# First feed-forward, block 0: normalised rows, key scores and choice of experts made inside layer 0's attention and handed over in SBUF

## The chip, the cores and the metric

One core of one Trainium2 chip runs the whole program in one launch. The metric is the device time of that launch in microseconds (us). The engines are TensorE (PE, matrix products and transposes), VectorE (DVE), ScalarE (ACT), GpSimd (POOL) and SyncE (SP), which issues nearly all transfers. Each has an instruction stream of its own, and they meet at semaphores only.

## The reference

Two layers on x, 2 x 2048 tokens of width 512, which the kernel treats as 4096 rows. Each layer is a cross attention on a context of 154 tokens and then a feed-forward, both with residual and with a normalisation of the rows ahead (layer 1's attention also normalises its output). All is float32. Layer 0's feed-forward is the stage that the change concerns:

```python
q = (hidden_states @ Wq).reshape(b, t, 2, H, RET // 2)      # H = 4, RET = 128
sim = jnp.einsum('btphn,hkpn->pbthk', q, keys)              # 64 keys on each of 2 sides
sc, ix = jax.lax.top_k(sim, KPH)                            # 8 best of each side
all_sc = (sx[..., :, None] + sy[..., None, :]).reshape(b, t, H, KPH * KPH)
scores, pk = jax.lax.top_k(all_sc, KPH)                     # 8 best of 64 pairs
idx = jnp.take_along_axis(all_ix, pk, axis=-1)              # of 2048 experts
w = jnp.einsum('btd,bthkd->bthk', hidden_states, down_embed[idx])
w = jax.nn.silu(w) * jax.nn.softmax(scores, axis=-1)
experts_states = jnp.einsum('bthk,bthkd->btd', w, up_embed[idx])
mlp = jax.nn.silu(hidden_states @ Wg + bg) * (hidden_states @ Wu + bu) @ Wd + bd
return mlp + experts_states
```

## The kernel before

Four stages run one after another: `attention(0)`, `ffn0`, `attention(1)`, `ffn1`. Between them lie clean-up of semaphores and a barrier, and the rows travel through DRAM (`scratch_x`). Every stage works on 8 blocks of 512 rows, a block being 4 tiles of 128. Products of float32 keep their precision by splitting each operand into a high and a low part; `split_product` (line 170) issues three matmuls for each. ACT makes the high part by a cast and DVE the low part by a subtraction, so that each operand that PE reads passes both engines.

**attention(0).** A block has 16 units (slots k = 0 to 15), one for each of 4 groups of heads and 4 tiles. In a slot PE makes the scores of unit u + 2 (line 736), turns the exponentials of unit u (746), weighs the values of unit u - 1 (768), does the `fills` of the slot, and turns the tail of unit u (756), for which `pv_done` of unit u - 1, DVE's `normalise`, must be there. DVE does in the same slot `top(u + 2)` (line 1030), `normalise(u - 1)` (1037, 1039), row statistics and the drains of the fills. ACT copies what was turned (868), makes exponentials (863) and drains. The fills are products and transposes of the neighbouring blocks (`xt` turned rows, `q`, `ot`, `out`), which share two accumulation banks in the order of the list `order`; a bank is taken when the fill two places back has been drained. Blocks 2, 5, 6 and 7 carry a further 16 fills each (`PHASES`), which mix the weights of the second feed-forward; its mixing matrices are made by POOL until about 535 us. ACT's square root for the next block's rows (line 798) stands in slot 2 of each block and needs another table than the exponential. Ahead of the blocks the product of Wq and the keys, `fold`, is made and written to DRAM.

**ffn0.** The stage loads rows, `fold` and biases, and then for block 0: `layernorm` (DVE), 16 transposes (line 1326), `high_row`/`low_row` into `xnT_s[0]`, scores against `fold_s` in 48 matmuls, copied by ACT over the rows (`keep_scores`, line 1458). Then come 32 units in each block. The first 16 are gated: products with Wg and Wu (`first` and `up`, 24 matmuls), SiLU on ACT, `hidden` on DVE; the last 16 are the 2048 experts in dense form (`first`, 12 matmuls), multiplied by `shares`. Two units later `second` adds the unit to the output (12 matmuls). `shares` holds the weight of each expert for each token. It comes from `sel`, the choice (`choose`, four parts for each tile, all on DVE but one exponential), turned by PE (line 1347) into `selT`; from that DVE makes `slot_s` and `spread` in 32 chunks (lines 1664 to 1673), PE multiplies them (line 1356), and DVE adds them up (`keep_shares`, line 1678). Two buffers serve the chunks in turn. A plan of unit numbers says where the next block's normalisation, transposes, scores and choice stand:

```python
FIRST, BODY, LAST = (8, 9, 13, 14, 1), (2, 4, 9, 12, 1), None
chunks_at = lambda u, own: [c for c in range(CHUNKS) if u == (9 + c * 7 // CHUNKS if own else c // 2)]
```

Blocks 1 to 6 run by `BODY`: two chunks in each of units 0 to 15, the next block's statistics in unit 2, transposes in 4 to 7, scores in 9 to 12, parts of the choice from 12 on. Block 0 runs by `FIRST` and has `own` set: it makes its own choice in units 0 to 7, two parts a unit, its chunks in units 9 to 15, four or five a unit, and block 1's rows from unit 8 on. Block 0 also splits the raw weights: each unit's are loaded into `w1` and `w2`, made high by ACT (1466, 1472) and low by DVE (1554 for Wg and Wu, 1559 for Wd), stored to DRAM, and read back already split in blocks 1 to 7. SP issues raw loads, stores and loads in the order of the units.

Of the kernel before, what the change touches and what calls it, by code (L numbers as in the profile page):

```python
# [23 lines left out]
P = 128  # L24
# [29 lines left out]
STAGES = 11  # L54
LOW = -3.0e38
# [171 lines left out]


# [20 lines left out]

ROWS_AT = (0, 1)  # L250
# [20 lines left out]
def attention(nc, a, s, layer, x_in, x_out):  # L271
# [15 lines left out]

    def fills(b, k):
        return [(kind, b + off, i) for kind, off, i in FILLS[layer].get(k, []) if 0 <= b + off < BLOCKS] + phase_fills(b, k)
# [15 lines left out]
    with ExitStack() as ctx:  # L305
        sem = make_sem(nc, pre)
        sb = lambda name, shape, dt=F32: ctx.enter_context(nc.sbuf_tensor(f"{pre}_{name}", shape, dt))
        ident = sb("ident", [P, P])
# [20 lines left out]
        row = sb("row", [P, D])  # L329
# [24 lines left out]
        else:  # L354
# [9 lines left out]
            ctx_k, ctx_r = sb("ctx_k", [P, CT])[:, :], sb("ctx_r", [P, DC * BATCH * REM])[:, :]  # L364
            vm, vr = [sb(f"vm{i}", [P, VM])[:, :] for i in range(2)], sb("vr", [P, VM])[:, :]
            kz_next = sb("kz_next", [P, KZ])[:, :]
# [4 lines left out]
            bk, bv = sb("bk", [P, FT]), sb("bv", [P, D])  # L371

            half_mask, half_bias = sb("half_mask", [P, 2]), sb("half_bias", [P, FT, 2])
            keyz, fold = sb("keyz", [P, RH, P]), sb("fold", [P, 2, DC, D], F32R)
            wq = sb("wq", [P, DC, D])
# [39 lines left out]
        emptied = {"up": ("fu_copied", FI), "down": ("fu_copied", FI), "exp": ("fu_low", FI), "con": ("fu_low", FI),  # L415
# [4 lines left out]
        with nc.Block() as block:  # L420
            @block.sync
            def _(sp):
# [161 lines left out]
                for b in range(BLOCKS):  # L584
                    if not layer and b in PHASE_OF:
                        begin(PHASE_OF[b])
                    for k in range(SLOTS + 1):
# [9 lines left out]
                        if b == BLOCKS // BATCH - 1 and k in again_at:  # L597
                            again(b, again_at[k])
                        for kind, _, i in phase_fills(b, k):
                            step(kind, i)  # L600
# [13 lines left out]
            def _(pe):  # L614
# [84 lines left out]

                def mix_in(kind, j):  # L700
# [20 lines left out]
                does = {"up": lambda b, j: mix_in("up", j), "exp": lambda b, j: mix_in("exp", j),  # L721
# [71 lines left out]
            def _(act):  # L793
# [23 lines left out]
                def drain(kind, b, i):  # L817
                    bank = bank_of((kind, b, i))
                    if kind in PHASES:
# [34 lines left out]
                    elif layer:  # L854
                        act.wait_ge(z["out"], b * TILES + i + 1)
                        act.wait_ge(z["stored"], b * 16)
                        act.copy(y[:, i, :], bank[:, :]).then_inc(z["y_copied"], 1)

# [40 lines left out]
                for b in range(BLOCKS + 1):  # L899
                    more = b + 1 < BLOCKS  # L900
                    for k in range(SLOTS):
# [12 lines left out]
                        if more and k in (AT + 3, AT + 4):  # L914
                            rows_normalised(b + 1, range(2 * (k - AT - 3), 2 * (k - AT - 2)))
                        for what in fills(b, k):
                            drain(*what)
                        if u < ALL:
                            copy_tail(u)
# [4 lines left out]
            def _(dve):  # L924
                own = Count(z["dve_step"])
# [1083 lines left out]
```

## Time and profile before

| | |
|---|---|
| three runs | 4516.7, 4515.91, 4528.85 us; median 4516.7 |
| profiled execution | 4521.79 us, span 4520.0 us |
| busy | PE 4265.7, weight loads 3471.3, DVE 2215.8, ACT 1541.0, POOL 446.9 us |
| mean granted TensorE clock | 0.971 of full speed |
| attention 0, last matmul ends | about 734.8 us |
| feed-forward 0, block 0 | first product 769.9 us, block 1's first product 1085.2 us |

Stages are best read as windows of time: length, busy time of each engine, and the clock granted to PE, where 1.00 is its upper level (2.4 GHz) all through and 0.50 the lower one (1.2 GHz). A matmul's duration includes some overlap with the next one, so starts that follow each other give its real price: 12 matmuls of 512 columns take 2.72 us at full clock.

### The profile page before, as it was taken

The page shows a single profiled execution, that of the slowest core. Times are in us where ns is not written, and L with a number is a line of the kernel's source. Part 1 is how long each engine was busy: PE and PEld are TensorE (multiplying, and loading weights), DVE is VectorE, ACT ScalarE, POOL GpSimd, SP SyncE. Part 2 cuts the span into 40 slices and gives each one's busy share as a digit, 9 for nine tenths or more (in the row PEclk, how much of TensorE's full clock was granted, in tenths as well). Part 3 has the DMA queues.
Part 4 walks back from the last instruction along what each step waited for, and adds up shares of the span by engine and source line. Part 5 has one row for each costly group of instructions (what it writes and reads, how often), then busy time and mean ns, then how long its engine had stood idle before and what let it go on. Part 6 is the DMA issues. An engine that isn't in the chain of part 4 may idle for free. (4 is left out here: it accounts for less than half of the span.)

```text
span 4520.0 us, 59503 instructions
## 1 busy us (share of the span) xinstructions
PE 4265.7 (94%) x21688; PEld 3471.3 (77%) x21688; DVE 2215.8 (49%) x5599; ACT 1541.0 (34%) x3175; POOL 446.9 (10%) x494
## 2 busy tenths in 40 slices
PE   6999997889999999999999999799999997999999
PEld 4767765668888888888888887577777775888887
DVE  3434434778666666666666663334444432222222
ACT  4555553313121212122121211344454441332332
POOL 8888600000000000000000000000000000000000
PEclk8999999889999999999999999899999998999999
DMA  6576746537464554645454554300110005001000
GB/s 210 142 204 151 222 142 232 215 119 268 163 202 175 187 191 156 210 153 201 159 200 158 200 186 146 132 15 29 32 37 30 28 20 214 28 28 56 28 28 37
DMA packets 189371, 602.49 MB, mean 133 GB/s; under 512 B 27960, under 2 KB 40456, under 8 KB 161084
## 3 DMA queue, kind: packets, MB, share of 16 engines
q1 hardware_dynamic: 175164, 548.75, 35.0%
q0 software_dynamic: 13952, 50.34, 4.8%
q8 instruction: 160, 2.62, 0.2%
q14 instruction: 95, 0.78, 0.0%
HBM read 488.85 MB, written 109.20 MB: 132 GB/s over the span
## 5 line engine op out<-in xcount | busy, mean ns | idle before, releaser
L170 PE MATMUL ff_work<-ff_xnT_s,ff_w_s 128*128 128x512 f32 x4608 | 1098.9, 392 | 1.1 <-ACT ff_xn L1458 0.7
L170 PEld LDWEIGHTS ff_work<-ff_xnT_s,ff_w_s 128*128 128x128 f32 x4608 | 871.5, 189 | 183.5 <-issue 1.3
L170 PE MATMUL ff_acc<-ff_w_s,ff_hid_s 128*128 128x512 f32 x3072 | 764.2, 398 | 0.0
L170 PEld LDWEIGHTS ff_acc<-ff_w_s,ff_hid_s 128*128 128x128 f32 x3072 | 575.1, 191 | 117.9
L1564 DVE TENSOR_TENSOR ff_hid_s<-ff_hid,ff_hid_s 128x512 fp32r<-128x512 f32 x256 | 176.8, 691 | 614.0 <-ACT ff_hid_s L1476 612.9
L170 PE MATMUL ff_acc<-ff_wcon,ff_room 128*128 128x512 f32 x1536 | 368.6, 390 | 0.0
L170 PE MATMUL ff_work<-ff_room,ff_wexp 128*128 128x512 f32 x1536 | 366.4, 389 | 1.6 <-DVE ff_room L1922 1.6
L1503 ACT ACTIVATE ff_silu<-ff_work,ff_bg 128x512 f32<-128x512 f32 x128 | 88.3, 690 | 771.6 <-PE ff_work L170 771.5
L768 PE MATMUL at_mixed<-at_v,at_ptS 128*128 128x66 f32 (+5 forms) x2560 | 327.7, 276 | 16.6 <-ACT at_ptS L877 16.6
L1030 DVE TENSOR_REDUCE at_mx<-at_score 128x4 f32<-128x616 f32 x256 | 202.9, 793 | 285.5 <-PE at_score L736 284.2
L768 PEld LDWEIGHTS at_mixed<-at_v,at_ptS 128*128 128x128 f32 (+1 forms) x2560 | 321.2, 199 | 21.8 <-ACT at_ptS L877 21.8
L170 PEld LDWEIGHTS ff_work<-ff_room,ff_wexp 128*128 128x128 f32 x1536 | 288.2, 188 | 61.7 <-issue 1.9
L1932 DVE TENSOR_TENSOR ff_room<-ff_act,ff_room 128x512 fp32r<-128x512 f32 x128 | 88.7, 693 | 499.5 <-ACT ff_room L1899 499.5
L170 PEld LDWEIGHTS ff_acc<-ff_wcon,ff_room 128*128 128x128 f32 x1536 | 287.7, 188 | 59.5
L863 ACT ACTIVATE at_probs<-at_score,at_mx 128x154 f32<-128x154 f32 x1024 | 315.6, 397 | 28.4 <-DVE at_mx L1030 24.9
L170 PE MATMUL at_acc<-at_xnT_s,at_wq_s 128*128 128x512 f32 x1152 | 285.0, 398 | 11.5 <-DVE at_oT_s L997 11.5
L170 PEld LDWEIGHTS at_acc<-at_xnT_s,at_wq_s 128*128 128x128 f32 x1152 | 210.4, 188 | 56.4 <-issue 14.6
L1503 ACT ACTIVATE ff_silu<-ff_work 128x512 f32<-128x512 f32 x128 | 76.6, 598 | 504.1 <-PE ff_work L170 504.1
L1894 ACT ACTIVATE ff_act<-ff_work,ff_bh 128x512 f32<-128x512 f32 x128 | 88.4, 690 | 445.8 <-PE ff_work L170 445.7
L868 ACT COPY at_ptS<-at_pt 128x512 f32<-128x512 f32 x256 | 150.3, 587 | 187.8 <-PE at_pt L746 187.3
L736 PE MATMUL at_score<-at_kz,at_qT 64*128 64x154 f32 (+1 forms) x1536 | 209.0, 378 | 0.0
L135 POOL MEMSET at_ident<- 128x128 f32 x2 | 0.4, 205 | 2085.9 <-POOLq L1961 2085.6
(192 smaller groups left out, 5448.9 us busy)
## 6 DMA issues: line engine op xcount, KB each, us to landing
ff_w_s<-scratch_w1s SPq DMA_DIRECT2D x112, 1024.0 KB, 4.8
ff_w_s<-scratch_w2s SPq DMA_DIRECT2D x224, 512.0 KB, 3.7
ff_w_s<-scratch_w1s SPq DMA_DIRECT2D x112, 512.0 KB, 4.1
at_bw<-in_up_w POOLq DMA_DIRECT2D x44, 512.0 KB, 5.5
at_bw<-in_down_w POOLq DMA_DIRECT2D x44, 512.0 KB, 6.0
ff_xin<-scratch_x SPq DMA_DIRECT2D x17, 1024.0 KB, 6.3
scratch_w1s<-ff_w_s SPq DMA_DIRECT2D x16, 1024.0 KB, 4.9
scratch_w2s<-ff_w_s SPq DMA_DIRECT2D x32, 512.0 KB, 5.6
```

The costliest lines, as they stand in the source:

```text
L135: pool.memset(ident[:, :], 0.0).then_inc(step, 1)
L170: last = pe.matmul(out, lhsT(x), rhs(y), start=start and k == 0, stop=stop and k == 2)
L736: last = pe.matmul(score[u % 2][:, r, spot * CTX:(spot + PAIR[layer]) * CTX], qT[rows, f, t * P:(t + 1) * P], kz[rows, f, :, :], start=Tru ...
L768: last = pe.matmul(sums[:, j * VW:(j + heads) * VW], ptS[u % 2][0:n, k, :], v[0:n, FIRST_OF[k]:FIRST_OF[k] + heads, g, :], start=k == 1, s ...
L863: act.activation(probs[u % 3][:, j, :], score[u % 2][:, r, spot * CTX:(spot + 1) * CTX], ACT.Exp, bias=mx[:, u % 2, 2 * r + spot:2 * r + s ...
L868: act.copy(ptS[u % 2][:, 0:GH, :], pt[:, :].rearrange("p (j k) -> p j k", j=GH)).then_inc(z["pt_copied"], 1)
L1030: dve.tensor_reduce(mx[:, u % 2, :].rearrange("p (r q) -> p r q", r=2), sc, AX.X, ALU.max, negate=True).then_inc(z["top_ready"], 1)
L1503: act.activation(silu[u % 2][:, :], work[at["first", u] % 4][:, :], ACT.Silu, bias=bias).then_inc(z["silu_done"], 1)
L1564: dve.tensor_tensor(hid_s[u % 4][:, 1, :], hid[u % 2][:, :], hid_s[u % 4][:, 0, :].bitcast(F32), ALU.subtract).then_inc(z["hid_ready"], 1)
L1894: act.activation(act_out[i % 2][:, :], work.buf(i)[:, :], ACT.Gelu, bias=bh[:, i:i + 1]).then_inc(work.free(i), 1)
L1932: dve.tensor_tensor(h[:, 1, :], act_out[i % 2][:, :], h[:, 0, :].bitcast(F32), ALU.subtract).then_inc(z["hid_ready"], 1)
```

## The change

The block of ffn0 that had a start of its own now gets it from attention(0), which can make it since block 0's output rows are ready when its block 1 is under way:

- block 1, slot 12: SP loads block 0's finished rows into a new tile `rows0`;
- block 2: DVE makes the statistics in slots 5 and 6, ACT the square root in slot 8, DVE the shift in slot 9, ACT normalises a tile in each of slots 10 to 13;
- blocks 3 and 4: fills `nt` (transposes into the shared tile `xnT`) and `ns` (scores, from `fold`, which is still in SBUF, copied over `rows0`), one in each of eight slots;
- block 6: one of the 16 parts of the choice at the end of each slot, ACT's exponential for it in the slot after;
- block 7, slot 1: fill `nc` turns the choice into the shared tile `selT`.

In ffn0 the prologue falls away, semaphores are raised at once for what is already done, `FIRST` is gone, and block 0 runs by `BODY` with two chunks a unit, its raw weights as before. The order at the start on SP: raw weights of unit 0, bg and bu, the other raw weights of units 0 and 1, rows of block 1, `fold`, bd. To make room in SBUF, tiles that attention(0) only uses early share storage with the two tiles that outlive it.

```diff
+FIRST_LOAD = (1, 12)
+FIRST_ROWS = {(2, 5): ("stats", (0, 1)), (2, 6): ("stats", (2, 3)), (2, 8): ("std", ()), (2, 9): ("shift", ()),
+              **{(2, 10 + i): ("rows", (i,)) for i in range(TILES)}}
+FIRST_FILLS = {(3, 3): ("nt", 0), (3, 5): ("nt", 1), (3, 7): ("nt", 2), (3, 12): ("nt", 3),
+               (4, 1): ("ns", 0), (4, 3): ("ns", 1), (4, 7): ("ns", 2), (4, 12): ("ns", 3), (7, 1): ("nc", 0)}
+FIRST_CHOICE = {(6, n): PARTS[n] for n in range(len(PARTS))}
...
     def fills(b, k):
-        return [(kind, b + off, i) for kind, off, i in FILLS[layer].get(k, []) if 0 <= b + off < BLOCKS] + phase_fills(b, k)
+        usual = [(kind, b + off, i) for kind, off, i in FILLS[layer].get(k, []) if 0 <= b + off < BLOCKS]
+        return usual + first_fills(b, k) + phase_fills(b, k)
...
+                        if not layer and (b, k) == FIRST_LOAD:
+                            sp.wait_ge(z["stored"], 16)
...
+                            sp.dma_start(rows0[:, :, :], rows_of(x_out[0])).then_inc(zf["loaded"], 16)
...
+                def nt(b, c):
+                    pe.wait_ge(zf["rows_ready"], TILES)
+                    bank = take(("nt", b, c))
+                    for t in range(TILES):
+                        last = pe.transpose(bank[:, t * P:(t + 1) * P], rows0[:, t, c * P:(c + 1) * P], ident[:, :])
+                    last.then_inc(z["nt"], 1)
+
+                def ns(b, t):
+                    pe.wait_ge(z["nt_low"], DC)
+                    pe.wait_ge(z["fold_low"], DC)
+                    bank = take(("ns", b, t))
+                    for c in range(DC):
+                        last = split_product(pe, bank[:, :], lambda x: xnT0[:, x, c, t * P:(t + 1) * P],
+                                             lambda y: fold[:, y, c, :], c == 0, c == DC - 1)
+                    last.then_inc(z["ns"], 1)
+
+                def nc_(b, i):
+                    pe.wait_ge(zf["chosen"], TILES)
+                    bank = take(("nc", b, i))
+                    for k in range(4):
+                        last = pe.transpose(bank[:, k * P:(k + 1) * P], sel0[:, k, :, :].rearrange("p t k -> p (t k)"), ident[:, :])
+                    last.then_inc(z["nc"], 1)
...
+                def soften(t):
+                    act.wait_ge(zf["soft_ready"], t + 1)
+                    act.activation(room0["soft"][:, :, :], room0["soft"][:, :, :], ACT.Exp).then_inc(zf["exp_done"], 1)
...
                         for what in fills(b, k):
                             drain(*what)
+                        if not layer and (b, k) in FIRST_CHOICE:
+                            if (b, k) == min(FIRST_CHOICE):
+                                dve.wait_ge(zf["ranks_made"], 1)
+                            choose_part(dve, zf, room0, sim0, sel0, firsts, 0, *FIRST_CHOICE[b, k], None)
...
-        FIRST, BODY, LAST = (8, 9, 13, 14, 1), (2, 4, 9, 12, 1), None
+        BODY, LAST = (2, 4, 9, 12, 1), None
...
-        chunks_at = lambda u, own: [c for c in range(CHUNKS) if u == (9 + c * 7 // CHUNKS if own else c // 2)]
+        chunks_at = lambda u: [c for c in range(CHUNKS) if u == c // 2]
...
-                for u in range(2):
-                    raw_w1(u)
-                    raw_w2(u)
+                raw_w1(0)
+                for t, name in ((bg, "bg"), (bu, "bu")):
+                    sp.dma_start(t[:, :], a[name]).then_inc(z["b_loaded"], 16)
+                raw_w2(0)
+                raw_w1(1)
+                raw_w2(1)
+                load_x(1)
+                sp.dma_start(fold_s[:, :, :, :].bitcast(F32), s["fold"].rearrange("p (x c n) -> p x c n", x=2, c=DC)).then_inc(z["fold_loaded"], 16)
+                sp.dma_start(bd[:, :], a["bd"].partition_broadcast(P)).then_inc(z["bd_loaded"], 16)
                 keep_w1(0)
-                load_x(1)
...
-                for c in range(DC):
-                    turn(0, c, work[c])
-                pe.wait_ge(z["w_loaded"], 4 * 16)
-                for t in range(TILES):
-                    score(0, 0, t, work[t])
...
-                one_block(0, 0, FIRST, True)
+                one_block(0, 0, BODY, True)
...
-                for c in range(DC):
-                    low_row(0, 0, c, c)
                 low_w1(0)
                 low_w2(0)
+                dve.wait_ge(z["id_step"], 5)
+                for c in range(2):
+                    chunk(0, c)
                 low_w1(1)
```

`choose_part` is the old `choose` made into a function of the file, with the same instructions; both stages call it. The drains of `nt` are a copy on ACT and a subtraction on DVE, those of `ns` and `nc` one copy on ACT each.

## Rows read from the trace of the kernel before

**Rows 1.** The page, busy time: us, share of the span, instructions.

```profile
PE 4265.7 (94%) x21688; PEld 3471.3 (77%) x21688; DVE 2215.8 (49%) x5599; ACT 1541.0 (34%) x3175; POOL 446.9 (10%) x494
```

**Rows 2.** Windows: length, busy PE, PEld, DVE, ACT, POOL, clock, DMA share, GB/s.

```profile
401.20:424.50 23.30, 19.91 (x108) 15.31 (x107) 9.89 (x18) 14.27 (x34) 20.06 (x22) 0.85 0.45 102
424.50:433.40 8.90, 8.77 (x59) 6.74 (x57) 3.83 (x8) 4.43 (x15) 7.54 (x8) 1.00 0.47 88
558.10:644.60 86.50, 82.09 (x471) 57.87 (x470) 31.86 (x72) 51.72 (x133) 0.00 (x0) 1.00 0.42 138
734.80:769.90 35.10, 14.77 (x66) 12.07 (x65) 11.27 (x21) 8.63 (x13) 0.82 (x5) 0.76 0.76 274
769.90:839.20 69.30, 65.56 (x289) 54.01 (x289) 59.42 (x259) 34.07 (x45) 0.00 (x0) 0.99 0.83 297
839.20:997.30 158.10, 117.15 (x460) 93.43 (x461) 108.62 (x242) 27.38 (x42) 0.00 (x0) 0.80 0.32 113
997.30:1085.20 87.90, 87.87 (x390) 72.44 (x389) 71.70 (x262) 45.56 (x76) 0.00 (x0) 1.00 0.81 292
1085.20:1335.60 250.40, 248.19 (x1157) 206.66 (x1156) 163.06 (x478) 56.27 (x89) 0.00 (x0) 0.99 0.54 186
```

**Rows 3.** Waits of PE, 740 to 1086 us: total, times, longest.

```profile
PE ff_work L1356 <- DVE ff_slot_s L1673: 40.9, 15, 4.0
PE ff_work L1326 <- DVE ff_xn L155: 18.1, 1, 18.1
```

**Rows 4.** Timeline, start of feed-forward 0: start, duration, instruction.

```profile
741.08 0.32 SPq L1213 DMA_DIRECT2D ff_xin<-scratch_x  x1
...
756.77 1.05 ACT L1466 CAST ff_w_s<-ff_w 128x1024 fp32r<-128x1024 f32 x1
...
757.85 1.22 DVE L1554 TENSOR_TENSOR ff_w_s<-ff_w,ff_w_s 128x1024 fp32r<-128x1024 f32 x1 [0.18 <-ACT ff_w_s L1466]
...
769.90 16.60 PE L170 MATMUL ff_work<-ff_xnT_s,ff_w_s 128*128 128x512 f32 x72 [0.68 <-ACT ff_xn L1458]
```

**Rows 5.** DMA issues, 740 to 1086 us: count, size, median to landing.

```profile
ff_w<-in_Wg SPq DMA_DIRECT2D x16, 256.0 KB, 5.2
```

**Rows 6.** Timeline of PE in block 1: units 0, 1, 3, 4 and 9.

```profile
1085.17 5.60 PE L170 MATMUL ff_work<-ff_xnT_s,ff_w_s 128*128 128x512 f32 x24
...
1094.28 5.60 PE L170 MATMUL ff_work<-ff_xnT_s,ff_w_s 128*128 128x512 f32 x24
...
1120.28 0.63 PE L1356 MATMUL ff_work<-ff_slot_s,ff_spread 128*128 128x128 f32 x4 [1.10 <-DVE ff_slot_s L1673]
...
1130.58 0.60 PE L1326 MATMUL ff_work<-ff_ident,ff_xn 128*128 128x128 f32 x4
...
1177.83 2.96 PE L170 MATMUL ff_work<-ff_fold_s,ff_xnT_s 128*128 128x512 f32 x12
```

**Rows 7.** Lines by form, DVE, 769 to 1085 us: busy, mean ns.

```profile
L1559 DVE TENSOR_TENSOR ff_w_s<-ff_w,ff_w_s 128x512 fp32r<-128x512 f32 x31 | 21.2, 684 | 0.1
```

**Rows 8.** Window of one gated unit of block 1, as rows 2.

```profile
1094.30:1103.40 9.10, 9.10 (x46) 7.64 (x45) 6.12 (x13) 1.20 (x2) 0.00 (x0) 1.00 0.53 181
```

**Rows 9.** Windows of one tile's choice: parts 0 and 1, then 2 and 3.

```profile
778.14:783.29 5.15, 5.15 (x24) 4.25 (x23) 4.68 (x40) 3.95 (x5) 0.00 (x0) 1.00 0.95 312
786.29:791.03 4.74, 4.74 (x22) 3.92 (x22) 4.32 (x20) 1.32 (x2) 0.00 (x0) 1.00 0.92 300
```

**Rows 10.** Timelines of ACT and of PE, attention 0, block 4.

```profile
402.94 1.28 ACT L798 ACT_TABLE_LOAD   x1
...
411.83 2.35 PE L768 MATMUL at_mixed<-at_v,at_ptS 128*128 128x66 f32 x10 [2.65 <-ACT at_ptS L877]
```

**Rows 11.** Block 6, slot 2, timelines of DVE and PE; PE's waits in attention 0.

```profile
568.52 0.79 DVE L1030 TENSOR_REDUCE at_mx<-at_score 128x4 f32<-128x616 f32 x1
...
571.97 0.27 PE L756 MATMUL at_mixed<-at_ident,at_probs 128*104 128x128 f32 x1
...
PE at_mixed L756 <- DVE at_o L1039: 7.8, 13, 0.6
```

More of the change, by code:

```diff
@@ L54 @@
 STAGES = 11
+PICKS = RH * TOPK
+SEL_STEPS = TILES * 44
+PARTS = [(t, part) for t in range(TILES) for part in range(4)]
 LOW = -3.0e38
@@ L1114, in ffn0 @@
     CHUNKS = P // STEP
-    SEL_STEPS = TILES * 44
-    PARTS = [(t, part) for t in range(TILES) for part in range(4)]
     with ExitStack() as ctx:
@@ L1205, in fills_before @@
         def fills_before(n):
-            return [max((m, what) for what, m in fills_of(plan, own).items() if m % 4 == n and what[0] != "none")[1]
-                    for plan, own in ((FIRST, True), (BODY, False))]
+            return max((m, what) for what, m in fills_of(BODY).items() if m % 4 == n and what[0] != "none")[1]
         with nc.Block() as block:
@@ L1415, in one_block @@
                             last.then_inc(z["up" if k else "first"], 1)
-                            if own and now:
-                                chunk(it, now[k], take("share", now[k]))
                         for c in turn_at(plan, i):
@@ L1493, in _, with one_block @@
                 high_w1(1)
-                for t in range(TILES):
-                    keep_scores(0, t, t)
-                act.wait_ge(z["w_loaded"], 4 * 16)
-                def one_block(it, side, plan, own):
-                    at = fills_of(plan, own)
+                act.wait_ge(z["b_loaded"], 2 * 16)
+                def one_block(it, side, plan, raw):
+                    at = fills_of(plan)
                     for u in range(UNITS0):
@@ L1655, in chunk @@
+                    choose_part(dve, z, room, sim, sel, st, nth, t, part, z["sel_turned"] if not isinstance(nth, int) or nth else None)
                 def chunk(it, c):
@@ L1720, in one_block @@
                             low_row(it + 1, 1 - side, c, at["turn", c])
-                        for k in range(2, len(now)):
-                            keep_and_make(k)
-                        for c in ([] if own else now):
+                        for c in chunks_at(u):
                             keep_shares(it, c, at["share", c])
-                        for t, part in (own_parts(u) if own else []):
-                            choose(mine, 0, t, part)
                         if plan and u == plan[0]:
@@ L1730, in one_block @@
                             choose(nexts, it + 1, t, part)
-                        for c in chunks_at(u + 1, own)[:2]:
+                        for c in chunks_at(u + 1):
                             chunk(it, c)
-                        if u == 1 and not own:
+                        if u == 1 and not raw:
                             add_up(it - 1)
```

401 lines of the change are left out of this document (228 added, 173 removed).

## The prediction

> **What bounds the kernel now.** I read the page first: TensorE (PE) is busy for 94% of the span and no other engine for more than 49% [rows 1], so a microsecond is won where PE waits or runs at its lower clock, and a microsecond of matmul put anywhere else is paid in full. Next I cut the trace into stages with the table by windows [rows 2]. The reader is to compare window length with PE busy and granted clock. Between the last matmul of attention 0 (734.8 us) and the first matmul of feed-forward 0's block 0 (769.9) PE works 14.8 us of 35.1. Block 0 itself lasts from 769.9 to 1085.2, 315.3 us, and has three parts: 69.3 us near full rate, 158.1 us in which PE is busy 117.2 us at a granted clock of 0.80, and 87.9 us at full rate. Block 1, which makes the same products, takes 250.4 us at 0.99. So block 0 loses about 70 us. The waits of PE in that stretch [rows 3] say on whom: 15 waits of up to 4.0 us, 40.9 us in all, for slot_s, which VectorE (DVE) makes chunk by chunk, and 18.1 us for the normalised rows xn. The 32 chunks are squeezed into units 9 to 15 there, since the experts must first be chosen in units 0 to 7; blocks 1 to 7 spread them over units 0 to 15.
>
> **The change, part by part. (a) The start of the stage.** Now the first transfer (xin) is issued at 741.08 and the first product of unit 0 starts at 769.90 [rows 4]; between lie load, statistics, transposes, scores. After, rows, scores and choice are already in SBUF, and only the first weight tile stands before unit 0: two loads, a cast by ScalarE (ACT, 1.05 us) and a subtraction by DVE (1.22 us) [rows 4]. A weight load lands 5.2 us after issue (the median) with the queue full [rows 5]; with nothing ahead of it I take 4.2, and 0.5 for the second load's issue: 741.1 + 0.5 + 4.2 + 1.05 + 1.2 = 748. Bounds 746 to 753. Saved: 21.9 us.
>
> **(b) Block 0 by the plan of the other blocks.** Base: block 1's 250.4 us less two second products that block 0 hasn't (units 30 and 31 of a block before): 12 matmuls of half a 24-matmul group of 5.4 us [rows 6], so 2.7 us each, 245.0 us. On top comes what block 0 alone does: it splits the raw weights, 1.22 + 0.68 us of DVE per gated unit [rows 4, 7]. A gated unit of the body takes PE 9.1 us [rows 6], and DVE is busy 6.1 of it [rows 8]; with the splits 8.0, so an ordinary unit still fits. It doesn't fit in three places. (1) Units 0 and 1 have no second product, so PE wants only 6.4 us against 8.0: 3.2 us, and 2.3 us of lower clock after the idle start (the start's window shows 0.76 [rows 2]): 5.5. (2) Unit 2 also holds the row statistics; the same place of block 1 already makes PE wait 1.10 us [rows 6], so the splits' 1.9 us come on top, and 1.1 of lower clock: 3.0. (3) In units 12 to 15 a part of the next block's choice is added. One tile's four parts take 5.15 + 4.74 = 9.9 us [rows 9]. Unit 12 has a score (2.96 us more of PE [rows 6]) and fits; units 13 and 14 come to about 10.2 and 11.6 us against 9.1: 3.6, with 1.6 for clock: 5.2. Sum 13.7, block 0 258.7 us, saved 315.3 - 258.7 = 56.6. The ungated half carries splits and parts today as well, and its window is 87.87 busy of 87.90 [rows 2]: nothing added. Bounds of the 13.7: 5, if PE's lag of two units hides (2) and (3), and 35, if every gated unit lost 1.3 us. The stores and raw loads keep their order on SP's queue; 1.5 MB a unit went through at 297 GB/s in units of 8.2 us [rows 2], and units now get longer. New on that queue is that fold and xin(1) stand ahead of the raw weights of unit 2; first needed some 15 us later, I cost them at nothing, 4 us if they land late.
>
> **(c) Put into attention 0.** PE is at 94 to 95% there, so its work counts whole: 16 transposes (four groups of 0.60), 48 score matmuls (four groups of 2.96, less overlap 2.8), one group of transposes for the choices 0.6 [rows 6]: 2.4 + 11.1 + 0.6 = 14.1 us. The second square root for block 2's slot 8: ACT loads a table of 1.28 us [rows 10] and another for the exponential behind it. The window in which blocks already do this holds PE at 0.85 of the clock and 19.9 busy of 23.3, and its wait is 2.65 us; a window without it has 1.00 and 8.8 of 8.9 [rows 2, 10]. That is 2 to 6 us; I take 4. Queued behind on ACT are exponential and copy of the next unit, and PE's weigh waits for these. The transfer of 1 MB of rows at block 1's slot 12 and ACT's rows in block 2 have two blocks of time: nothing; if the load were late, DVE's statistics would hold top(u+2), but nine slots lie between the two. The 16 parts of the choice are 4 x 9.9 = 39.6 us of DVE in block 6, which has 31.9 us of DVE in 86.5 [rows 2]: 71.5, it fits on average. Behind a part wait top(u+2) and normalise(u-1), and for normalise waits PE's tail transpose. Slot 2 is the tightest: top starts at 568.52, normalise ends about 1.2 us later, and PE's tail transpose comes at 571.97 [rows 11]. A part of 2.2 to 2.9 us ahead leaves it just in time. PE waits 13 times 0.60 us for the same operation in bare slots today [rows 11]. Walking all 16 slots so, I get late normalises in slots 2 and 3 and late copies of turned rows in 7 and 9, 3 us together. Bounds 0 and 39.6 (every part on the path). Sum of (c) 14.1 + 4 + 3 = 21.1 us, between 14 and 60.
>
> On the table load the Trainium skill, "ScalarE: Activation LUTs", section "What ACT_TABLE_LOAD costs", says that a switch costs a load of about 1.28 us and a drain of nearly 1.4 more; the trace agrees on the load (1.28 us). By that rule the two switches would be 5.3 us of ACT, and the sum would come out some 1 us later if PE waited for all of it.
>
> **The sum.** -21.9 - 56.6 + 21.1 = -57.4 us against the profiled execution, whose span is 4520.0 and whose time is 4521.8: 4464.4. The median of the runs, 4516.7, lies 5.1 below it, so I forecast 4459 for the median, 1.3% faster. One measurement of this kernel can tell some 0.3% (13.6 us) from no change. The likeliest case's own range is 4443 to 4475.
>
> **Rivals.** *R1, DVE becomes the bound of block 0's first half.* For it: 40.9 us of waits for the same operation today [rows 3]. Against it: those came with four chunks per unit, now it is two, and blocks 1 and 2 hardly wait. If the splits brought a wait to each of 16 units, about 35 us on top instead of 13.7, and half of it again in clock: +32, 4491. *R2, the parts of the choice lie on attention's path.* 39.6 instead of 3 gives 4496. *R3, slower: the waits in block 6 break the clock.* The window of the chunks shows that waits of 3 to 4 us strewn between matmuls keep the granted clock at 0.80 in the mean [rows 2, 3]. If block 6 ran wholly at 1.2 GHz, its 82.1 us of PE would take 82 more; with R2's 37: 4459 + 119 = 4578. It decides only when attention loses over 78.5 us, the gain of (a) and (b). Against it: block 6 has a clock of 1.00 with PE waiting 4.4 us in 86.5. The Trainium skill, "TensorE: Matmul & The Clock Gate", section "HAM oscillation", describes this: work in short bursts between waits falls back to the lower clock at each burst. By that rule the outcome would be R3's, or in block 0 R1's; the trace agrees where the chunks stand. *R4, more gained.* The scores fill blocks 3 and 4 with solid matmuls, where the clock is 0.85 in places now; at 1.00 these give back some 10 us, and block 0 runs like block 1 with 5 us on top: 4441. *R5, the change doesn't do what it says:* block 0 would still wait for something at the old place (fold, xin(1) or raw weights late), and only (a) be won: about 4516.
>
> **How the numbers follow.** Forecast 0.60, R4 0.15, R1 0.09, R2 0.07, R3 0.03, R5 0.02, several of R1, R2 and R5 together (4520 to 4540) 0.04. The range 4438 to 4492 takes in forecast, R4 and R1. Faster by over 0.3% (below 4503): 0.92; within 0.3%: 0.03; slower: 0.05.
>
> **What would show it.** In the profile after: first product of feed-forward 0 within 14 us of attention's last matmul (a); 255 to 265 us from there to block 1's first product, waits for slot_s under 15 us, granted clock 0.95 or more (b); attention 0 ending 18 to 25 us later, with block 6 under 95 us (c). Wrong if waits for slot_s stand in most gated units, if block 6 shows repeated waits for o or ptS over 1 us, or if unit 2 waits for raw weights.

## The result, and where the time went

The changed kernel takes 4484.5 us (median of 4 runs, 4482.3 to 4489.1) against 4522.8 (4 runs, 4515.9 to 4528.9) on the same chip: ratio 0.9928, 95% interval 0.9914 to 0.9943. It is faster, by 0.7%, where 1.3% was forecast. In profiled executions it is 4482.3 us against 4521.8, a gain of 39.5 us, where the sum gave 57.4: 17.9 us are missing.

First the same stages as in [rows 2], read from the table by windows of the changed kernel (length of the window in us, then busy time of PE, of its weight loads PEld, of DVE, ACT, POOL with the number of instructions, granted clock, DMA share, GB/s). They are attention blocks 4, 5 and 6, and the feed-forward's blocks 0, 1 and 2, each from its first product to the next block's:

```profile
411.00:490.20 79.20, 78.80 (x488) 60.62 (x487) 32.83 (x72) 45.28 (x120) 67.67 (x72) 1.00 0.59 150
490.20:581.10 90.90, 86.73 (x597) 71.80 (x595) 45.53 (x130) 50.80 (x130) 35.19 (x39) 0.98 0.67 212
581.10:677.90 96.80, 86.12 (x476) 61.08 (x474) 57.89 (x249) 52.28 (x137) 0.00 (x0) 0.96 0.42 130
...
765.30:1034.80 269.50, 254.53 (x1133) 207.04 (x1134) 205.73 (x536) 96.18 (x152) 0.00 (x0) 0.97 0.72 261
1034.80:1284.90 250.10, 248.15 (x1157) 206.64 (x1156) 162.94 (x478) 56.20 (x89) 0.00 (x0) 0.99 0.55 185
1284.90:1538.60 253.70, 251.55 (x1157) 205.52 (x1155) 163.89 (x479) 56.86 (x89) 0.00 (x0) 1.00 0.53 180
```

The same blocks of the kernel before, as far as [rows 2] does not have them (attention blocks 4 and 5, feed-forward block 2):

```profile
406.20:481.80 75.60, 71.22 (x438) 55.02 (x437) 32.93 (x70) 43.26 (x116) 64.39 (x69) 0.95 0.62 153
481.80:573.80 92.00, 86.62 (x599) 72.04 (x597) 43.37 (x87) 52.04 (x133) 43.29 (x46) 0.98 0.70 224
...
1335.60:1584.50 248.90, 246.82 (x1158) 205.38 (x1156) 163.34 (x479) 56.70 (x89) 0.00 (x0) 1.00 0.53 182
```

Attention block 6 has grown by 10.3 us (86.5 before), block 0 has shrunk by 45.8, and block 2 of the feed-forward, which the change does not touch in its code, is 4.8 us longer at the same clock and with the same number of matmuls. Block 1 is not longer. Its even-numbered sisters 4 and 6 are (253.5 and 253.0 us against 249.0 and 250.1), the odd ones are not.

Then the chain of engines at the start of the feed-forward, the timeline of PE and two lines of SP's queue (start, duration):

```profile
752.79 0.39 PE L173 MATMUL at_acc<-at_wo_s,at_oT_s 128*128 128x512 f32 x1
765.30 8.20 PE L173 MATMUL ff_work<-both_xnT,ff_w_s 128*128 128x512 f32 x24 [12.12 <-DVE ff_w_s L1735]
773.34 1.00 PE L1542 MATMUL ff_work<-ff_slot_s,ff_spread 128*128 128x128 f32 x8
774.18 5.82 PE L173 MATMUL ff_work<-both_xnT,ff_w_s 128*128 128x512 f32 x24
786.52 1.08 PE L1542 MATMUL ff_work<-ff_slot_s,ff_spread 128*128 128x128 f32 x4 [6.52 <-DVE ff_slot_s L1783]
```

```profile
759.60 0.33 SPq L1412 DMA_DIRECT2D ff_w<-in_Wg  x1
...
763.29 0.43 SPq L1456 DMA_DIRECT2D ff_xin<-scratch_x  x1
764.07 0.33 SPq L1474 DMA_DIRECT2D ff_fold_s<-scratch_fold  x1
...
766.65 0.71 SPq L1412 DMA_DIRECT2D ff_w<-in_Wu  x1
```

The gap of 35.1 us [rows 2, 4] is 12.1 now. But at 786.52 PE comes out of a wait of 6.52 us. The releaser named is slot_s. DVE makes it, and had stood behind a cast of ACT (its L1647), which waited 7.8 us for the last line above: the raw weights of unit 2, landed at 780.5, 14 us after issue (5.2 was the median of before [rows 5]). Block 0's waits, answering to [rows 3] (us in total, times, longest), are otherwise what was hoped for:

```profile
PE ff_work L1542 <- DVE ff_slot_s L1783: 14.9, 8, 6.5
PE ff_work L173 <- DVE ff_w_s L1735: 12.1, 1, 12.1
```

Last, the costliest groups of PE by name (count, busy us, mean ns). The two tiles hold the same shape and feed the same kind of product, and one is dearer:

```profile
L173 PE MATMUL ff_work<-both_xnT,ff_w_s 128*128 128x512 f32 x2304 | 565.0, 399 | 12.1 <-DVE ff_w_s L1735 12.1
L173 PE MATMUL ff_work<-ff_xnT_s,ff_w_s 128*128 128x512 f32 x2304 | 543.5, 389 | 0.9 <-issue 0.9
```

The shared tile's 399 ns hold block 0 too, with its stretches of lower clock; in blocks 2, 4 and 6 it is 396.

So the missing 17.9 us split without a remainder: attention ends 18.4 us later where 21.1 were forecast (-2.7), the start takes 12.1 where 13.2 were (-1.1), block 0 takes 269.5 where 258.7 were (+10.8), and from block 1 on the kernel takes 3445.7 us where it took 3434.8 before and nothing was forecast (+10.9).

That compares one profiled execution with one, and attention is the less certain part. In the executions profiled for the experiments below in which attention 0 is the same code (two have a 4-byte pad there), its last matmul ends at 721.6 and 736.1 us for the kernel before (734.9 in its own) and at 745.8 to 759.5 in five of the changed kernel (753.2 in its own). The means, 730.9 and 752.0, lie 21.1 us apart. So a single difference in attention is good to some 7 us. Part of the spread is how long the clock stays at its lower level: from 110 to 160 us it is granted 1.00 in the changed kernel and 0.82 in e1_tile, where the edit changes addresses only.

### The profile page after: what moved, and what is told of

It is laid out like the page before. It is cut to its first block and busy times, and to the rows that moved or that the text cites. A ratio compares the mean times of both kernels' runs of the same rounds, so it can differ in the third digit from the quotient of the medians.

```text
span 4480.5 us, 59518 instructions
## 1 busy us (share of the span) xinstructions
PE 4262.9 (95%) x21688; PEld 3456.6 (77%) x21688; DVE 2214.4 (49%) x5596; ACT 1532.2 (34%) x3172; POOL 446.0 (10%) x495
## 5 line engine op out<-in xcount | busy, mean ns | idle before, releaser
L173 PE MATMUL ff_work<-both_xnT,ff_w_s 128*128 128x512 f32 x2304 | 565.0, 399 | 12.1 <-DVE ff_w_s L1735 12.1
L173 PE MATMUL ff_work<-ff_xnT_s,ff_w_s 128*128 128x512 f32 x2304 | 543.5, 389 | 0.9 <-issue 0.9
L173 PEld LDWEIGHTS ff_work<-both_xnT,ff_w_s 128*128 128x128 f32 x2304 | 436.3, 190 | 117.9 <-DVE ff_w_s L1735 12.6
L173 PEld LDWEIGHTS ff_work<-ff_xnT_s,ff_w_s 128*128 128x128 f32 x2304 | 432.3, 188 | 91.6 <-issue 1.7
L912 PE MATMUL at_mixed<-at_v,at_ptS 128*128 128x66 f32 (+5 forms) x2560 | 327.2, 276 | 18.1 <-ACT at_ptS L1044 18.1
```

What stands on the lines that cost most here:

```text
L173: last = pe.matmul(out, lhsT(x), rhs(y), start=start and k == 0, stop=stop and k == 2)
L912: last = pe.matmul(sums[:, j * VW:(j + heads) * VW], ptS[u % 2][0:n, k, :], v[0:n, FIRST_OF[k]:FIRST_OF[k] + heads, g, :], start=k == 1, s ...
```

## The experiments

The median of the kernel before was 4519.8, 4520.6, 4519.4 and 4512.8 us in the four sessions, so ratios are compared where there are any. "24 products" is the mean time from the first matmul of a 24-matmul group (one gated unit) to the next matmul behind it, in blocks 1 to 7. Distances are the start of the row tile less the start of the first weight tile w1_s0 in a partition of SBUF, reduced by multiples of 8192 bytes; the starts are those that the compiled program lists.

**Why is the shared tile slow?** It lies at 16512, the other side's at 78624, w1_s0 at 103200. In these 24 products the row tile is the moving operand and w1_s the weights. Three kernels start with 4-byte pads, each of which moves what lies behind it by 32 bytes. e1_tile has three: the shared tile moves by 32 bytes, the feed-forward's others by 64. e2_rest has no pad in the feed-forward: the shared tile and the others move by 32 alike. e3_before_rest has that pad alone, in the kernel before.

```
+        sb(two_stages, "pad", [P, 1])         # ahead of the shared xnT; in e1_tile
+        sb("pad", [P, 1])                     # two more: ahead of attention's rows0, behind ffn0's eps
         shared["xnT"] = sb(two_stages, "xnT", [P, 2, DC, BLOCK], F32R)
```

> The changed kernel with its shared row tile (the stationary-side rows of every even block) started 32 bytes later in SBUF, at 16544 instead of 16512; a 4-byte pad tile ahead of it, and two more so that every other tile keeps its offset within 64 bytes. After the change 24 products that read the shared tile as the moving operand take 5.61 us and 24 that read the other side's tile 5.44, and even blocks 2, 4 and 6 of the feed-forward last about 4.5 us longer than in the kernel before. Theory A (the tile's offset within 64 bytes, or its offset against that of the weights, is what slows it): 5.44 us in every block, pitches of even blocks back to 244 to 246 where they are 248.6 to 253.7 by one start to the next, and 17 us less in all: ratio to the kernel before 0.988 to 0.9895. Rival B (the place matters as a region at the low end of SBUF, or the tile belongs to another allocation): still 5.61 us, ratio 0.9928. Rival C (the missing gain lies in block 0 and attention alone): ratio unchanged too.

> As the kernel with the shared tile moved by 32 bytes, but with the first feed-forward's own tiles (weights, the other side's rows, hidden activations) moved by 32 bytes too, so that the shared tile starts 32 bytes past a multiple of 64 and all others on a multiple of 64. If the moving tile's own offset counts, the shared tile is fast (24 products in 5.44 us, even blocks) and the other side slow (5.61, odd blocks), and the second products, whose moving operand is then also on a multiple of 64, grow by 1 to 2 per cent too: +17 to +50 us. If what counts is whether the two operands have the same offset within 64 bytes, even blocks stay slow (5.61) and odd blocks fast (5.44). If it is the region, even blocks are slow as well; this run doesn't tell that apart, the run with the shared tile alone does.

> The kernel before, with a 4-byte pad tile after its feed-forward's small constants, so that all its large tiles (both row tiles, weights, hidden activations) start on a multiple of 64 bytes instead of 32 past one; operands keep the same offset against each other. If the absolute offset counts, all blocks slow down: first products 5.61 us for 24 instead of 5.44, about +4.5 us a block or more, 4550 us and above. If only the offset of one operand against the other counts, nothing changes: 4520 +-8 us.

Measured: with the shared tile moved by 32 bytes 4476.6 us, ratio 0.9908 (0.9890 to 0.9925), 24 products in 5.53 us: half of theory A's effect, which neither A nor B had foreseen. With the rest moved too, 4481.8 us (one run), even blocks 5.63 and odd ones 5.46: not the moving tile's own offset. With all of the kernel before moved, 4512.1 us (one run) and 5.47: not the absolute offset. What is left is the distance of the two tiles that a product reads: e1_tile alone changes it, and its time too. The next three vary that alone, by moving small tiles behind the large ones in the allocation, or by a pad in the kernel before:

```
-        ident = sb("ident", [P, P])
-        eps = sb("eps", [P, 1])
-        bg, bu, bd = sb("bg", [P, FI]), sb("bu", [P, FI]), sb("bd", [P, D])
+        bd = sb("bd", [P, D])
         ...
+        ident = sb("ident", [P, P])
+        eps = sb("eps", [P, 1])
+        bg, bu = sb("bg", [P, FI]), sb("bu", [P, FI])   # e5_by128 moves ident and eps alone
```

> The changed kernel with the feed-forward's identity matrix and eps tile (544 bytes) allocated behind its other tiles instead of ahead of them. The shared row tile (at 16512) then lies at a multiple of 128 bytes from the weight tile w1_s0 (at 102656), 3968 over a multiple of 8192; in the kernel before both row tiles lay at a multiple of 8192 from it, in the changed kernel 96 over a multiple of 128, and with the shared tile moved by 32 bytes 64 over one. Measured so far for 24 products: 5.46 us at a multiple of 8192, 5.53 at 64 over, 5.63 at 96 over. Theory (the distance of the two operands counts, by 128 bytes): 5.46 us, matmuls on the shared tile at 389 ns as on the other side's. Rival (only a larger multiple, up to 8192, is free): between 5.5 and 5.63 us, 391 to 396 ns. Rival (region of SBUF): 5.63.

> As the run with identity and eps moved behind, and the two bias columns (128 bytes) too: the shared row tile then lies at a multiple of 4096 bytes (not 8192) from the weight tile. Theory (the distance of the operands counts): 389 ns and 5.46 us for 24 products on the shared tile, even blocks 4 us shorter than in the changed kernel, 4482 - 17 = 4465 +-6 us. Rival (region): 396 ns, 4482.

> The kernel before with a 4-byte pad tile between its two row tiles: the even blocks' tile stays where it was, and the odd blocks' tile and the weights move by 32 bytes, so that only the distance of the even blocks' tile to the weights changes, from a multiple of 8192 bytes to 32 less. If the distance of the operands slows the changed kernel's first products, this one shows it without the change: matmuls on 24-product groups of even blocks at 5.53 to 5.63 us instead of 5.46, odd blocks as before, +10 to +20 us in all. If it does not: 4520 us and no difference between even and odd blocks.

Measured:

```
kernel          distance (mod 8192)   24 products
before          0                     5.47 us
changed         3424                  5.63
e2_rest         3424                  5.63
e5_by128        3968                  5.61
e1_tile         3392                  5.53
e9_by4096       4096                  5.46
e6_before_pad   8160                  5.61
```

(Even blocks where the two tiles differ; their odd blocks have 5.46, and 5.47 in e6_before_pad.) The costliest groups of e9_by4096 on the two tiles, from 1110 us to the end of block 7:

```profile
L173 PE MATMUL ff_work<-ff_xnT_s,ff_w_s 128*128 128x512 f32 x1973 | 465.3, 389 | 0.7 <-issue 0.7
L173 PE MATMUL ff_work<-both_xnT,ff_w_s 128*128 128x512 f32 x1728 | 407.3, 389 | 0.0
```

and its windows for blocks 0, 1 and 2:

```profile
758.00:1024.30 266.30, 251.43 (x1133) 208.07 (x1134) 205.68 (x536) 96.16 (x152) 0.00 (x0) 0.96 0.73 264
1024.30:1274.30 250.00, 248.09 (x1158) 206.61 (x1157) 162.99 (x478) 56.29 (x89) 0.00 (x0) 0.99 0.55 185
1274.30:1523.20 248.90, 246.64 (x1158) 205.33 (x1156) 163.52 (x479) 56.78 (x89) 0.00 (x0) 1.00 0.54 183
```

Block 2 is back at 248.9 us and the whole at 4461.4 us (one run). Its blocks 0, 2, 4 and 6 are 3.2, 4.8, 4.6 and 3.1 us shorter than the changed kernel's: 15.7 us by placement. From block 1 on it takes 3435.4 us, which is the 3434.8 of the kernel before again. The whole is 20.9 us shorter; 7.4 of them lie ahead of the feed-forward, where the edit changes nothing, and belong to attention's spread. e5_by128 took 4473.0 us (one run) with products nearly as slow as the changed kernel's, for the same reason. And the kernel before shows the loss when only its own even tile's distance is shifted by 32 bytes (4534.1 us, one run; blocks 2 and 3):

```profile
1337.30:1590.80 253.50, 250.96 (x1157) 205.46 (x1156) 164.09 (x481) 56.66 (x89) 0.00 (x0) 1.00 0.53 180
1590.80:1839.80 249.00, 246.76 (x1158) 205.62 (x1158) 162.16 (x476) 55.99 (x88) 0.00 (x0) 1.00 0.53 180
```

So it is shown that the distance costs these matmuls up to 3%, and that the change brought it in by allocating the tile elsewhere. By 128 bytes (e5) is not enough, 4096 is; which step between decides was not tried. That a weight load reads one tile while a matmul reads the other is an explanation that no run isolates.

**Why was unit 2 late?** The loads of block 1's rows and of the folded keys move behind the raw weights:

```
-                load_x(1)
-                sp.dma_start(fold_s...)   sp.dma_start(bd...)
                 keep_w1(0)
                 for u in range(UNITS0):
                     keep_w1(u + 1); keep_w2(u)
+                    if u == 0: load_x(1)
+                    if u == 1: sp.dma_start(fold_s...); sp.dma_start(bd...)
```

> The changed kernel with SP's order at the start of the first feed-forward changed alone: rows of block 1 are loaded after the raw weights of units 2 and 3, the folded keys and bd after those of unit 3 and 4. In the changed kernel ScalarE waits 7.77 us and TensorE 6.5 us at unit 2 for those raw weights, with a lower clock behind it. Theory (the queue ahead of them made them late): TensorE's wait there goes to 0 to 2 us and block 0 gets 7 to 11 us shorter, ratio to the kernel before 0.990 to 0.9915. Rival (they are late because the raw tile is free late, whatever stands ahead): wait unchanged, ratio 0.9928.

4474.5 us, ratio 0.9907 (0.9889 to 0.9924). Block 0 goes from 269.5 to 261.2 us; its waits:

```profile
PE ff_work L173 <- DVE ff_w_s L1737: 12.3, 1, 12.3
PE ff_work L1544 <- DVE ff_slot_s L1785: 8.5, 7, 3.6
```

Ahead of unit 2's products PE now waits 0.5 us instead of 6.5, as the theory said, so the queue ahead of those weights was the cause, and 8.3 us its price in block 0. The longest wait left, 3.6 us, stands ahead of unit 4's products behind block 1's row statistics; the changed kernel waits 3.2 there. The ratio alone would not show this, as its interval overlaps with the changed kernel's.

**What do the choice parts cost?** Attention block 6 lost 10.3 us where 3 were forecast. The first attempt spread them over two blocks, the second moved them to block 4:

```
-FIRST_CHOICE = {(6, n): PARTS[n] for n in range(len(PARTS))}
+FIRST_CHOICE = {(5 + n // 8, n % 8 * 2): PARTS[n] for n in range(len(PARTS))}                       # e7
+FIRST_CHOICE = {((4, 4 + n) if n < 12 else (5, n - 12) if n < 15 else (6, 0)): PARTS[n] ...}        # e11
```

> The changed kernel with the sixteen parts of block 0's choice spread over 32 unit slots (every second one of attention blocks 5 and 6) instead of all sixteen of block 6. In the changed kernel attention block 6 lasts 96.8 us against 86.5 before, where 3 us were forecast for these parts. Theory (a part in each slot keeps VectorE behind, so that TensorE waits for row halves and copies that stand behind it, and its clock falls once): blocks 5 and 6 together 4 to 8 us shorter, ratio to the kernel before 0.9910 to 0.9920. Rival (each part costs its own DVE time on the path wherever it stands): no difference, 0.9928.

> The changed kernel with the parts of the choice for tiles 0 to 2 in unit slots 4 to 15 of attention block 4, those of tile 3 in slots 0 to 2 of block 5 and slot 0 of block 6, instead of all sixteen in block 6. Spread over blocks 5 and 6 they cost more, not less: block 5 went from 90.9 to 116.8 us with eight parts, with TensorE waits of 3.9 and 6.2 us and three stretches at half clock, and block 6 from 96.8 to 90.3. Theory (a part costs nothing where TensorE is busy throughout and has few VectorE results to wait for, and much where a fill waits for VectorE, since the wait also drops the clock): block 4, 99 per cent busy and without fused products, stays at 79 to 82 us, block 5 at 91 to 95, block 6 falls to 86 to 90: 5 to 10 us gained, ratio 0.9905 to 0.9918. Rival (each part costs its VectorE time wherever it stands): the three blocks together stay within 2 us of 266.9, ratio 0.9928. Rival (any other place is worse than block 6 alone, as the last one was): above 0.994.

Both theories were wrong by a wide margin, and so were the rivals by which a part costs the same everywhere; the last rival, that any other place is worse, came true: 4506.0 us for the spread (ratio 0.9966, 0.9952 to 0.9980) and 4516.6 for block 4 (0.9999, 0.9987 to 1.001). The second eats the whole gain. The windows of block 5 with eight parts, of block 6 with eight, and (second fence, the other kernel) of block 4 with twelve:

```profile
484.50:601.30 116.80, 98.42 (x599) 80.84 (x599) 66.19 (x205) 52.72 (x135) 41.02 (x44) 0.87 0.57 175
601.30:691.60 90.30, 82.69 (x473) 58.10 (x473) 42.59 (x150) 51.10 (x133) 0.00 (x0) 1.00 0.42 134
```

```profile
415.60:533.50 117.90, 97.97 (x481) 74.36 (x479) 88.12 (x284) 44.01 (x120) 100.20 (x106) 0.81 0.51 124
```

In block 6, where POOL (GpSimd) has no instruction, eight parts cost 3.8 us (90.3 against 86.5). In block 5 eight cost 25.9 (116.8 against 90.9), and in block 4, beside POOL all through, twelve cost 38.7 (117.9 against 79.2). In block 5 POOL works until about 532 us: up to there PE waits 13.1 us in 4 waits, and 5.1 us in 2 behind it, so a part of the 25.9 is not POOL's doing. Nor does any run have the parts in block 4 without POOL: its share of the 38.7 is argued from the held operations. The timeline of block 4 shows how POOL's part comes about:

```profile
471.61 1.27 POOL L184 TENSOR_TENSOR at_bt<-at_by,at_bw 128x512 f32<-128x512 f32 x1
471.66 2.74 DVE L264 TENSOR_TENSOR at_first_hot<-at_first_best 128x256 f32<-128x256 f32 x1
472.83 1.27 POOL L185 TENSOR_TENSOR at_bt<-at_by,at_bw 128x512 f32<-128x512 f32 x1
```

DVE's operation begins 0.05 us behind the first of two POOL operations and ends 0.3 us behind the second's end (474.10). In the changed kernel's block 6 it takes 0.42. The same line in both kernels, DVE's product of two SBUF tiles (minimum, median, maximum ns), first block 4's kernel, then the changed one:

```profile
L286 DVE TENSOR_TENSOR at_first_hot<-at_first_hot,at_first_placef x4: 692/3611/3895, 446.7 to 534.4; 128x512 f32<-128x512 f32 x4
```

```profile
L286 DVE TENSOR_TENSOR at_first_hot<-at_first_hot,at_first_placef x4: 691/692/693, 581.7 to 657.8; 128x512 f32<-128x512 f32 x4
```

Operations with one operand in PSUM keep their time beside POOL (the subtraction at L1172 takes 691 ns in both). In e7_spread fewer are held: this line once, at 1098 ns, and the longest is a sum of two 128x32 tiles, 2647 instead of 192. In block 4 ACT's exponentials come late behind the held operations, and PE's tail transposes with them (18.1 us in 7 waits, up to 4.8), and the granted clock goes to 0.81. The Trainium skill, "SBUF — State Buffer", section "SBUF: two separate sides", describes a port pair that VectorE and GpSimd share and that one of them holds for a whole instruction, which VectorE needs with two SBUF inputs. The trace agrees: 3611 ns instead of 692, and DVE's operation above is held over two of POOL's in a row. It was not in the forecast's reckoning at all, and block 6 was cheap only since GpSimd's last such operation ends at 531 us, 50 us earlier.

**Together.** The three edits, the same with one square root less, and the last with the parts late (slots 10 to 14 of block 5 and eleven slots of block 6, all behind GpSimd's end):

> Three edits on the changed kernel together: row tile at a multiple of 4096 bytes from the weights (4461 us alone, one run), raw weights of unit 2 ahead of the rows of block 1 and of the folded keys (4474.5 alone, ratio 0.9907), choice parts in attention block 4. If the three add up (20, 10 and 5 to 10 us): 4447 to 4455 us, ratio 0.983 to 0.986. If the choice in block 4 costs as much as in block 6: 4456, 0.9865.

> As the kernel with three edits, and block 0's statistics and square root moved to slots 0 to 3 of attention block 2, where the attention's own square root stands in slot 2, so that the two share one load of the function's table. The forecast gave 4 us for the second load. Theory: 1 to 4 us below the kernel with three edits. Rival (four statistics more in slots 0 and 1 delay VectorE there by 2.7 us, and the load was partly hidden): no difference, within 2 us.

> The row tile at a multiple of 4096 bytes from the weights, the raw weights of unit 2 ahead of block 1's rows and of the folded keys, and the choice parts in unit slots 10 to 14 of attention block 5 and eleven slots of block 6 (0, 2, 4, 6, 8, 10 to 15). With the parts in block 4 VectorE's operations between two SBUF tiles took 3762 ns instead of 692, 1925 instead of 416, while GpSimd was multiplying the mixing matrices; GpSimd's last such operation ends at 531 us, before slot 10 of block 5. Theory (the parts are dear only while GpSimd works, or where two of them and a fill fall in one unit): those operations take 692 and 416 ns throughout, block 5 lasts 91 to 93 us, block 6 88 to 93 against 96.8 in the changed kernel, and the whole 4444 to 4452 us, ratio 0.982 to 0.985. Rival (any part in block 5 is dear, by its fused products rather than by GpSimd): block 5 over 98 us, whole 4458 us or more.

The three edits give 4494.4 us, 0.9955 (0.9937 to 0.9972): their choice parts stood in block 4 and ate the gain, as e11 alone showed in the same session. Moving the square root beside the attention's own gives 4497.6, 0.9952 (0.9935 to 0.9969): no difference that can be measured, with block 2 at 96.2 us against 97.5. The edit does take one pair of table loads out of block 2 (two loads instead of four), but the intervals are some 8 us to either side, and block 2 of the kernel before spreads from 90.6 to 97.1 us in its three executions, so neither 0 nor 4 us is excluded. The last kernel is the best of all: 4454.0 us (5 runs, 4450.5 to 4464.7), ratio 0.9870 (0.9846 to 0.9893), just outside the 4444 to 4452 expected. Its blocks 5 and 6:

```profile
483.10:575.80 92.70, 86.86 (x595) 70.82 (x593) 54.38 (x187) 52.57 (x135) 41.28 (x45) 1.00 0.68 222
575.80:669.80 94.00, 85.89 (x475) 60.24 (x475) 49.30 (x192) 49.70 (x133) 0.00 (x0) 0.96 0.40 128
```

Five parts in block 5 are cheap (92.7 against 90.9), and line 286's operations take 691 to 694 ns, so the rival that blames block 5's own products falls and the part about GpSimd holds. But together the two blocks win only 1.0 us over the changed kernel (186.7 against 187.7, and 178.5 before), where block 6 alone was to fall from 96.8 to 88 to 93. In the five other executions with the changed kernel's attention the two blocks take 187.1 to 191.9, and 175.7 and 180.6 in the two others with the old one, so the new places may have won 0 to 5 us. Without GpSimd beside them the sixteen parts cost about 8 us here and 12 in the changed kernel, in the mean of its six; why they cost that and not 3 is not isolated. Its block 0 takes 258.7 us with both fixes in.

## Why the forecast was near, and where it missed

The median was 25.5 us above the forecast of 4459: inside the range given in the end, but outside the likeliest case's own 4443 to 4475. The range reaches that high for R1's sake, and R1 did not happen, so being inside it is partly luck. The direction and the mechanism were right; of the size a third of the gain was missing. Of the 25.5 us, 17.9 are the terms below. Another 5.4 are the step from the profiled execution to the median, which rested on three runs: with the fourth the median of the kernel before is 4522.8, not 4516.7.

**(a), the start: right.** 12.1 us instead of 35.1, 13.2 forecast. The first product came 5.7 us after SP's first issue, 6.9 were reckoned.

**(b), block 0: right in its plan, wrong in one step that was costed at nothing.** "New on that queue is that fold and xin(1) stand ahead of the raw weights of unit 2; first needed some 15 us later, I cost them at nothing, 4 us if they land late" is the step that failed. They landed 14 us after issue, not 5.2, since eleven loads, the 2 MB of fold among them, and a store were put out within 6 us (from 760 to 790 us the transfers move 369 GB/s in the mean): e4 prices the step at 8.3 us. The reckoning of the queue was also too low: a unit moves 2.3 MB, with 0.8 MB of raw loads beside the 1.5 MB of stores that it counts. The rest of the 10.8 us is placement (3.2 us in e9; together they overshoot by 0.7). With both taken away block 0 takes 258.7 us, which was the forecast of (b) to the tenth; some luck is in the tenth. Its 13.7 us of own cost thus hold as a sum, and the waits stand where they were put: 1.7 us in the first units, 4.7 behind the row statistics, 3.9 beside the parts of the choice. A wait in every gated unit, as in R1, did not come: they are nine, 10.4 us in all.

**(c), attention: nearly right as a sum, 18.4 for 21.1, by errors that cancel.** That is luck, and the 21.1 between the means of all executions more so. The choice parts cost 10.3 us of block 6, not 3, and up to 16 in the other executions (block 6 takes 96.7 to 102.5 us in the six, 86.4 in all three of the kernel before). The walk through the slots had normalise and the turned rows late. The turned rows (xnT_s) are late, by more than it gave; no wait for normalise shows, but one for ptS, the copy that PE's weigh needs (PE's waits in block 6, before and after):

```profile
PE at_acc L708 <- DVE at_xnT_s L993: 3.0, 3, 1.2
PE at_mixed L768 <- ACT at_ptS L877: 0.9, 1, 0.9
...
PE at_acc L852 <- DVE at_xnT_s L1172: 7.3, 3, 3.0
PE at_mixed L912 <- ACT at_ptS L1044: 3.3, 3, 2.5
```

These are 6.7 us more. The rest is clock: behind the wait of 3.0 us PE is granted 0.50 from 613.4 to 620.2 us, which block 6 had not before. Against that the solid score products gave clock back: the stretch of block 4 carries 36 of the 48, 8.4 us at 0.234 each, and grew by 3.6, its granted clock going from 0.95 to 1.00. That is R4's mechanism, at the size of some 5 us. The second square root, taken at 4 us, cannot be told from nothing (e12 against e13). By the price of a switch in the Trainium skill, "ScalarE: Activation LUTs", section "What ACT_TABLE_LOAD costs", it would have been 5.3 us of ACT; the traces show the loads at 1.28 us each, and no run resolves what of it reached PE.

**No term: the place of the row tile.** The sum let blocks 1 to 7 run as before, since their code is the same. From block 1 on it cost 10.3 us by e9, of the 10.9 that are missing there, and 3.2 in block 0. The diff shows it: the tile moves to an allocation of its own.

**The signs named.** Of the forecast's own, the start (12.1 us, under 14), attention's end (18.4 later), the waits for slot_s (14.9, barely under 15) and block 0's clock (0.97) held. Block 0's length (269.5, not under 265) and block 6 (96.8, not under 95) did not. Of the signs of being wrong, unit 2's wait for raw weights came, and of the waits for ptS over 1 us in block 6 there was one (2.5 us). These are the places where the runs found a price.

**Rivals.** R2 was a quarter of the way true (10.3 of 39.6). R3 did not come, but e11 shows how near its mechanism lies: with the parts two blocks earlier the gain is gone, at 0.81 of the clock in that block. R4's clock came in block 4, its block 0 not. R5's raw weights did come late, at 8 us instead of the whole of (b).

## What to carry to other kernels

Work moved into another stage meets that stage's neighbours: look in the windows for what GpSimd does there, for VectorE's operations on two SBUF tiles can go from 0.7 to 3.6 us beside it (128x512, the median of four), while those with an operand in PSUM stayed at 0.7. And a difference of a few us in a stage that runs at two clocks wants more than one profiled execution: attention's end moved by 14 us with the same code. If blocks whose code is unchanged get longer at the same clock and count, compare the mean time of the same matmul by tile name, and look at where the allocation put the two operands. And a load that is needed soon goes ahead of megabytes that are not, even where the queue looks short.

## What the hardware showed that was not expected

The time of the gated units' 128x512 float32r matmuls depends on the distance between the starts of moving tile and weight tile: 226 to 227 ns from one to the next at multiples of 4096 bytes, and a pattern of 224 to 240 ns at 3392, 3424, 3968 and 8160 above a multiple of 8192, nearly the same in every group. Over the changed kernel that is 15.7 us, 0.35% of the time, from a row of the allocation. A distance is not the only thing that brings such steps: the second products show 224 to 236 ns in the kernel before too, in all 106 groups looked at that follow the chunks' small matmuls and in none of the 90 that follow first products; no run looked into that. The scores, in which the same tile is the weight side, take 394 ns in the changed kernel against 395 for the other side's tile, and both 389 in e9_by4096, so the kernel before paid a little there too.
